# A cross-attention and FFN layer on eight cores: the load of the key weights moved from SyncE's queue to ScalarE's

**Profiler page.** One profiled execution on the slowest core, in us unless ns is written; L12 is line 12 of the kernel. 1 busy time (PEld: TensorE's weight loads), 2 busy tenths in 40 slices (PEclk: granted clock), 3 DMA queues, 4 the chain that ended last, 5 costly groups with the idle time before them and its releaser, 6 DMA issues.

```text
span 338.8 us, 6159 instructions; the slowest of 8 cores (337.8 to 338.8 us)
## 1 busy us (share of the span) xinstructions
PE 311.2 (92%) x2058; PEld 252.6 (75%) x2058; DVE 245.4 (72%) x417; ACT 256.2 (76%) x585; POOL 156.1 (46%) x148
## 2 busy tenths in 40 slices
PE   0468798999999999999989999999999999999993
PEld 0257685888888888888867788888888878888872
DVE  7955666777786867979998977677775775555564
ACT  4613599999999999999989965766566865665664
POOL 2466592050422305240201868757657766556540
PEclk9997999999999999999999999999999999999999
DMA  5998598949497794959500000000000110000003
GB/s 112 279 264 137 87 127 149 129 91 149 70 162 106 111 109 66 147 191 138 92 2 2 2 0 0 2 0 1 3 0 0 63 62 0 2 1 0 1 2 124
DMA packets 14255, 25.27 MB, mean 75 GB/s; under 512 B 2064, under 2 KB 3344, under 8 KB 14096
## 3 DMA queue, kind: packets, MB, share of 16 engines
q1 hardware_dynamic: 14224, 24.88, 41.1%
HBM read 10.19 MB, written 2.10 MB: 36 GB/s over the span
## 4 chain that ended last, share of the span: by engine, by line
PE 77%; ACT 7%; DVE 4%; DMA 4%; SPq 3%; issue 2%; POOL 2%; ACTq 0%; DVEq 0%
PE et_ps L1854 9%; PE scores L1836 8%; PE scores L1837 8%; PE et_ps L1128 7%; PE misc_b L1117 6%; PE misc_a L1117 5%; PE av_ps L1209 5%; PE misc_c L1117 4%; PE misc_b L1854 4%; PE av_ps L1854 4%; PE misc_a L1836 4%; PE scores L1187 4%; PE misc_a L1837 4%; DMA x_all<-in_x 4%; ACT e L473 3%; PE misc_b L1128 3%
## 5 line engine op out<-in xcount | busy, mean ns | idle before, releaser
L473 ACT ACTIVATE e<-scores,shift 128x128 f32<-128x128 f32 x256 | 74.4, 408 | 2.1 <-DVE shift L853 1.9
L1615 POOL TENSOR_TENSOR part<-part 128x512 f32<-128x512 f32 x43 | 57.4, 1339 | 12.4 <-DVE part L1760 12.4
L1760 DVE SCALAR_TENSOR_TENSOR part<-scores,gu_scale_columns,part 128x512 f32<-128x512 f32 x58 | 43.4, 749 | 26.2 <-ACT part L1677 25.7
L1677 ACT ACTIVATE part<-scores,gu_scale_columns 128x512 f32<-128x512 f32 x58 | 39.9, 689 | 25.5 <-PE scores L1837 24.1
L853 DVE TENSOR_REDUCE shift<-scores 128x4 f32<-128x512 f32 x64 | 43.1, 685 | 13.2 <-PE scores L1187 13.2
L1836 PE MATMUL scores<-zT,w_gu 128*128 128x512 f32 x116 | 46.4, 400 | 0.5 <-DVE part L1760 0.4
L1837 PE MATMUL scores<-zT,w_gu 128*128 128x512 f32 x116 | 45.3, 390 | 0.0
L1622 POOL TENSOR_TENSOR h<-part,h 128x512 fp32r<-128x512 f32 x21 | 27.4, 1307 | 30.8 <-ACT h L1700 30.8
L482 ACT ACTIVATE et<-et_ps 128x512 f32<-128x512 f32 x64 | 38.9, 630 | 1.2 <-PE et_ps L1128 1.0
L1128 PE MATMUL et_ps<-ident,e 128*128 128x128 f32 x256 | 37.7, 275 | 1.3 <-ACT e L473 1.3
L1854 PE MATMUL et_ps<-w_dn,h 128*128 128x512 f32 x132 | 36.7, 390 | 0.0
(11 more groups left out here) (139 smaller groups left out, 643.4 us busy)
## 6 DMA issues: line engine op xcount, KB each, us to landing
kstack<-kT SPq DMA_DIRECT2D x48, 128.0 KB, 6.8
qstack<-qT SPq DMA_DIRECT2D x24, 256.0 KB, 5.6
x_all<-in_x SPq DMA_DIRECT2D x8, 256.0 KB, 8.9
out<-x_all SPq DMA_DIRECT2D x8, 256.0 KB, 2.0
dn_scale<-in_L_ffn_down_scales SPq DMA_DIRECT2D x1, 1408.0 KB, 6.8
packed<-in_L_ffn_gate_up_packed SPq DMA_DIRECT2D x5, 256.0 KB, 5.8
ctx<-in_ctx SPq DMA_DIRECT2D x8, 128.0 KB, 7.8
wkv_raw<-in_L_xattn_Wkv SPq DMA_DIRECT2D x2, 512.0 KB, 9.2
```

What stands on the lines that cost most here:

```text
L473: last = act.activation(b.e[u % 2][:, i * P:(i + 1) * P], S[u % 2][:, i * P:(i + 1) * P], ACT.Exp, bias=b.shift[u % 2][:, i:i + 1])
L1615: engine.tensor_tensor(x[:, :], x[:, :], b.part[kind][1][i % RING][:, :], ALU.add).then_inc(sem.up_added if kind else sem.gate_added, 1)
L1677: act.activation(part[:, :], bank[:, :], ACT.Copy, scale=scale).then_inc(sem.act_scaled, 1)
L1760: dve.scalar_tensor_tensor(out=part[:, :], in0=bank[:, :], scalar=scale, in1=part[:, :], op0=ALU.mult, op1=ALU.add).then_inc(sem.dve_scale ...
```

**Timings so far.**

| what | value |
|---|---|
| time, median of 3 runs | 341.44 us (340.77 to 341.58) |
| profiled execution | 340.57 us, span of its slowest core 338.8 us |
| spans of the 8 cores | 337.8 to 338.8 us |
| PE busy | 311.2 us (92%) |
| ACT / DVE / POOL busy | 76% / 72% / 46% |
| chain that ended last, by engine | PE 77%, ACT 7%, DVE 4%, DMA 4%, SPq 3% |
| DMA busy, in tenths, by microsecond from 0 | 0175896648 999989989999 ... |
| landing of the key weights after their issue | 6.6 us |

**Computes.**

```python
x = x + xattn(layernorm(x), ctx, pos, pos, Wq, Wkv, Wout, bout)
x = x + ffn(layernorm(x), gate_up_packed, gate_up_scales, down_packed, down_scales)

def xattn(x, ctx, pos_map, ctx_pos_map, Wq, Wkv, Wout, bout):
    q = x @ Wq                                  # 32 heads of 16
    k, v = split(ctx @ Wkv, 2)
    q, k = rope(q, pos_map), rope(k, ctx_pos_map)
    w = softmax(q @ k^T / sqrt(16))
    return (w @ v) @ Wout + bout

def ffn(x, ...):                                # 4-bit weights with scales per group of 128
    gate, up = split(x @ dequant(gate_up)^T, 2)
    y = (silu(gate) * up) @ dequant(down)^T
    return y / sqrt(mean(y * y) + 1e-6)
```

**Modification.** The load of the key weights leaves SyncE's list, where it was the fourth transfer, and becomes the first instruction of ScalarE's. Its source, destination and semaphore are the same.

```diff
             load_ctx(0)
             sp.dma_start(tmp.pos[:, :, :], A_pos).then_inc(sem.pos_loaded, 16)
             load_x(0)
-            sp.dma_start(tmp.wkv[:, :, 0:DIM], A_wkv[:, 0:DIM].rearrange("(k p) n -> p k n", p=P)).then_inc(
-                sem.wk_loaded, 16)
             sp.dma_start(tmp.wq[:, :, :], A_wq.rearrange("(k p) n -> p k n", p=P)).then_inc(sem.wq_loaded, 16)
...
+            act.dma_start(tmp.wkv[:, :, 0:DIM], A_wkv[:, 0:DIM].rearrange("(k p) n -> p k n", p=P)).then_inc(
+                sem.wk_loaded, 16)
             ctx_hi(0)
             sine_tables()
             exponential_table()
```

**Outcome.** New time over old: 1.0072, so slower.

The kernel became slower. In runs taken side by side the changed kernel took 343.91 us (median) against 341.51 us, a ratio of 1.0072 (95% interval 1.005 to 1.0094), about 2.5 us. The prediction was 341.0 us, at most 342.1.

A forecast was written before the change was run, and what follows sets the result against it. The start was taken to hang on VectorE's wait for the second x tile, with at most 22.56 - 21.62 = 0.94 us to win. About half gave 341.44 - 0.45 = 341.0 us, range 339.9 to 342.1 us.

The forecast's parts named there:

- The first part: Key weights' earlier landing gains nothing; ScalarE absorbs the 0.43 us issue; delays to the first heads carry to the end.
- The step that failed: On ScalarE: a context tile crowded by a microsecond costs nothing, taken up by its 2.66 us wait for the angles.
- the second wait: ScalarE's 2.66 us wait for the angles, after its 0.88 us wait for the first context tile.
- Issuing the second x tile 0.43 us earlier: In SyncE's list: the earlier issue alone wins little, as DMA engines are nearly full from 9 us.
- Filling idle DMA engines: In the first microseconds: engines are partly idle and a second queue can fill them; the gain must come from there.
- the wait named as the limit: VectorE's 3.78 us wait for the second x tile, delaying the query product to 22.56 us; at most 0.94 us winnable.
- the 0.45 us of gain: At the query product's start: about half of the 0.94 us bound is won, taken off 341.44 us.
- The strongest way to slower: Queues share DMA engines badly; second x tile lands a microsecond later, carried to the end: 342.4 us; slower by over 0.3%: 0.13.

**Why the prediction was wrong.**

The prediction said that the key weights' earlier landing gives nothing, that ScalarE can absorb the issue and a later context tile, that the wait for the second x tile would shrink because a second queue fills idle DMA engines, and that the time would be 341.0 us. The change measured 1.0072 times the time before (1.005 to 1.0094), 343.9 us. The first part held: the earlier key weights won nothing, ScalarE absorbed its own delays, and what the first heads lose is carried to the end.

- Main cause: the key weights, 512 KB, now go out at 0.73 us, ahead of the 8 KB of positions issued at 1.19 us. In the slowest core only the key weights' queue moves data from 4 to 6 us. The positions land 5.4 to 8.4 us after their issue, not 1.8 to 2.4, and VectorE starts the angles at 6.6 to 9.6 us, not 5.05. Its fixed order carries that on: the first exponential starts 1.6 to 5.6 us later than the 38.7 us of before, and from there to the end the cores need 299.4 to 299.6 us (299.1 to 299.4 before). Delaying VectorE alone by 3.9 us, with the loads in their old places, made the first exponentials 3.9 us late on the four cores that lost nothing more to TensorE's clock, and the kernel slower by a ratio of 1.0083.
- The step that failed: "If the key weights crowd that context tile by a microsecond, the second wait takes it up." That looked at ScalarE's waits only. The context tile was crowded, and harmlessly: without the positions' load two cores whose context tile was 1.1 us late began their exponentials at 38.8 and 38.9 us (38.8 and 38.7 before). But two more transfers stand behind it in SyncE's list, the positions and x tile 0; the slack of their reader, VectorE, was not looked at, and their delay was put at nothing where it measured 1.5 to 4.6 us. The positions' landing had 5.05 - (1.18 + 1.9) = about 2 us of slack. ScalarE's 2.66 us wait for the angles could not absorb anything, since the angles themselves moved: it grew to 6.45 us.
- Issuing the second x tile 0.43 us earlier: this went the other way. It is issued at 10.5 to 13.6 us by core, before 9.1 to 10.0, since a load ahead of it in SyncE's list waits for VectorE's statistics of x tile 0, and these are late.
- Filling idle DMA engines: wrong. From 2 to 8 us a core moved 1.18 MB in the mean of the eight cores before (0.80 to 1.53), and 1.18 MB after (0.70 to 1.57). A second queue changed the order of the bytes, not their number in the mean. The two cores that got least in this time, 5 and 6 with 0.70 and 0.80 MB, started the angles last. The Trainium skill, page "DMA: Bandwidth & Descriptors", section "Issuing engines are not separate DMA queues", says that transfers issued by different engines run on the same 16 DMA engines and interleave; the traces agree in the total. The same page, section "Queues, rings and completion order", says that a DMA engine takes turns between queues, a whole packet of typically 9 to 17 descriptors at a time. The key weights' queue shows 272 entries in the profile, nearly all of 2 KB. Taken as one descriptor each, they are 17 for each of the 16 engines: an estimate by that page's figure is about one turn. That would fit the stretch in which the other queue stands still, but no run here shows an engine's turns.
- Was it the queue or the order? The order. With the key weights first in SyncE's own list, and one queue, the kernel was slower still, 1.0115 times. With ScalarE's issue one place later, behind the rounding of the context tile, the angles start at 5.05 us on all cores; the loss that is left, 1.0034, starts with the key weights' own landing at 13 to 14 us, behind the query weights. Before the change they landed at 2.12 + 6.6 = 8.7 us in the slowest core (7.0 to 9.6 by core), and ScalarE took them at 10.03 us. In two transfers of 256 KB, the first as ScalarE's first instruction and the second behind the rounding, the ratio was 1.0027.
- Are the positions alone the cause? No. Without their load the changed kernel still took 1.0036 times the time before: x tile 0, next in the list, held VectorE to 8.2 to 9.3 us on four cores. Positions and x tile 0 share the cause.
- The second x tile: the wait named as the limit was real before, but only in the slowest core did it cost 0.9 us (query product at 22.56 us, 21.6 to 21.7 on the other seven). After the change VectorE comes so late that the tile is there on all but one core, where it waits 0.16 us for it (in the slowest core its statistics start at 22.78 us without a wait). So the 0.45 us of gain had nothing to come from.
- The strongest way to slower was given as 342.4 us, by a late second x tile. The direction happened, the mechanism and the size did not: the reader delayed was the one at the very start, where nothing behind it had slack.
- A second part is TensorE's granted clock. On four of the eight cores it fell from 2.4 to 1.2 GHz for a while between 38 and 46 us, after TensorE had idled 2 us for the value tile; six matmuls on the chain took 2.5 to 2.8 us in place of 1.6, and the first exponential came another 0.9 to 1.2 us later. Other cores had the same idle time and kept their clock. Three cores of the kernel before had such a fall at 25 to 30 us, where it cost nothing. In every profile with a late start, that with VectorE alone delayed among them, three or four cores lost 0.3 to 1.3 us between query product and first exponential; in the profile before none did. That is one profile of each kernel, and the cause of the fall is not shown.

What stays open: whether the DMA engines' turns or something ahead of them holds back SyncE's queue; why some cores wait so much longer than others; and where the clock falls. The last bears on the time: with VectorE alone delayed by 3.9 us the fastest core's span grew by 3.9 us (338.0 to 341.9), but the kernel's time, that of the slowest core, by only 2.8 (342.09 to 344.92), as the kernel before had its slowest core 2.3 us above the fastest and the delayed one 1.3.

**What to carry to other kernels.**

Before a large load is moved ahead, on whatever queue, list the small transfers that were issued up to then and find the slack of each one's reader, on every engine. Here two queues moved no more bytes in the busy start; they only reordered them, so the bytes first needed must be first in flight. Look also for loads that wait for that reader: a late reader delays them in turn. And a load that lands before it is read (7.0 to 9.6 us and 10.03 us here) has nothing to win from going earlier, while its slack, 0.4 to 3.0 us by core, is all that it can give away before its reader waits.

**What the runs showed that was not expected.**

- A transfer of 8 KB issued 0.46 us after one of 512 KB on the other queue landed up to 6.5 us later than without it (8.4 against 1.9 us).
- Half the bytes in front gave less than half the delay: with 256 KB ahead the positions landed 3.4 us after their issue in the mean of the cores, with 512 KB 6.9 us, and 2.1 us with none. With 256 KB VectorE's own earlier fill hid the delay on seven cores of eight.
- In all these kernels, the one before too, one instruction of VectorE (`kr<-x_all,mv,rstd`, the first) takes 3.70 us, while the same instruction on other tiles takes 0.55 us in the median. It starts 0.09 us after a fill of 3.51 us on GpSimd. In the changed kernel it is on the chain that ended last. No run here moves that fill away, so its part is not shown.
- The start is slow: in the kernel before the slowest core moved 61 to 199 GB/s from 2 to 9 us with the DMA engines 40% to 90% busy, and 406 to 408 GB/s from 10 to 13 us. The line has one number per microsecond, from 0:

```profile
GB/s 0 19 173 199 104 166 139 111 61 172 406 408 406 252 210 265 236 217 340 311 394 349 252 178 145 78 143 152 141 164 135 135 133 133 131 121 6 0 16 25
```
